# The first tile of a selective scan: first products by quads on VectorE, other order of the first broadcasts

**Trace summary.** One profiled execution on the slowest core, in us unless ns is written; L12 is line 12 of the kernel. 1 busy time (PEld: TensorE's weight loads), 2 busy tenths in 40 slices (PEclk: granted clock), 3 DMA queues, 4 the chain that ended last, 5 costly groups with the idle time before them and its releaser, 6 DMA issues.

```text
span 2466.3 us, 23889 instructions; the slowest of 8 cores (2456.5 to 2466.3 us)
## 1 busy us (share of the span) xinstructions
PE 1808.6 (73%) x6962; PEld 815.8 (33%) x6962; DVE 2250.6 (91%) x2252; ACT 1389.1 (56%) x2323; POOL 2115.7 (86%) x684
## 2 busy tenths in 40 slices
PE   1667667767767766776776676676569899799888
PEld 0212222222222222222222222222125455598777
DVE  3399999999999999999999999999969999799878
ACT  0466666666666667666676766666533222365322
POOL 1499999999999999999999999999949899666356
PEclk9788888888888888888888888888779999899899
DMA  5566777666777766677776666777610000000001
GB/s 160 94 98 114 113 104 119 109 94 100 119 109 106 118 107 95 104 121 105 110 120 97 97 111 116 104 114 117 102 48 0 0 1 0 1 14 13 10 25 45
DMA packets 123251, 205.75 MB, mean 83 GB/s; under 512 B 23792, under 2 KB 28912, under 8 KB 121968
## 3 DMA queue, kind: packets, MB, share of 16 engines
q1 hardware_dynamic: 120288, 202.72, 50.0%
q10 hardware_dynamic: 2832, 1.49, 0.3%
HBM read 13.29 MB, written 4.19 MB: 7 GB/s over the span
## 4 chain that ended last, share of the span: by engine, by line
POOL 37%; issue 16%; DVE 15%; PE 15%; DMA 7%; ACT 5%; SPq 3%; ACTq 1%; POOLq 0%; DVEq 0%
POOL arena L1003 18%; PE bank L424 15%; POOL arena L1013 7%; DMA arena<-arena 6%; POOL over L1022 5%; SPq L365 3%; DVE v_part L1303 3%; POOL arena L994 3%; DVE arena L1174 3%; POOL over L1025 3%; DVE arena L1166 2%; ACT bank L728 2%; POOL over L1028 1%; DVE arena L1313 1%; ACT L733 1%
## 5 line engine op out<-in xcount | busy, mean ns | idle before, releaser
L1166 DVE TENSOR_TENSOR_SCAN arena<-bank,state,arena 128x512 f32<-128x512 f32 x1024 | 1225.8, 1263 | 58.2 <-issue 46.4
L1003 POOL TENSOR_TENSOR arena<-arena 128x2048 f32<-128x2048 f32 x256 | 1154.3, 4542 | 10.2 <-DMA arena<-arena 10.2
L728 ACT ACTIVATE bank<-arena,a_neg 128x512 f32<-128x512 f32 x1024 | 700.4, 688 | 545.0 <-DVE arena L1166 539.8
L424 PE MATMUL bank<-arena,w_early 128*128 128x512 f32 x960 | 526.4, 671 | 77.5 <-ACT arena L781 34.0
L424 PE MATMUL bank<-arena,w_c 128*128 128x512 f32 x704 | 406.6, 714 | 153.9 <-DVE arena L1182 152.0
L424 PE MATMUL bank<-arena,sum_sel 128*32 128x512 f32 x2048 | 317.3, 708 | 252.9 <-DVE arena L1174 249.7
L1013 POOL TENSOR_TENSOR arena<-arena 128x2048 f32<-128x2048 f32 x96 | 434.0, 4521 | 66.0 <-ACT state L717 66.0
L1174 DVE TENSOR_TENSOR arena<-arena,bank 128x2048 f32<-128x2048 f32 x160 | 362.8, 2267 | 16.0 <-PE bank L424 15.9
L424 PEld LDWEIGHTS bank<-arena,w_early 128*128 128x128 f32 x960 | 188.8, 212 | 422.4 <-issue 361.7
L424 PEld LDWEIGHTS bank<-arena,w_c 128*128 128x128 f32 x704 | 159.2, 232 | 360.1 <-DVE arena L1182 184.2
L424 PE MATMUL bank<-v_part,w_hl 128*128 128x256 f32 x1728 | 227.7, 292 | 22.0 <-DVE v_part L1303 19.4
(11 more groups left out here) (136 smaller groups left out, 1911.8 us busy)
## 6 DMA issues: line engine op xcount, KB each, us to landing
arena<-arena SPq DMA_DIRECT2D x512, 256.0 KB, 4.7
arena<-arena SPq DMA_DIRECT2D x768, 64.0 KB, 4.0
xres<-in_x SPq DMA_DIRECT2D x8, 1024.0 KB, 12.7
out<-arena SPq DMA_DIRECT2D x16, 256.0 KB, 2.0
arena<-over SPq DMA_DIRECT2D x32, 64.0 KB
arena<-in_w SPq DMA_DIRECT2D x2, 576.0 KB, 5.8
arena<-in_t_rot SPq DMA_DIRECT2D x1, 1024.0 KB, 6.9
arena<-in_conv_rows ACTq DMA_DIRECT2D x1, 512.0 KB
```

Of the source, the lines that this page charges most:

```text
L424: return pe.matmul(dst, lhs, rhs, start=start, stop=stop)
L728: act.activation(da_ps[i % DA_BANKS][:, :], delta_rep[h][:, d, :], ACT.Exp, scale=a_neg[:, QUADS * k + d:QUADS * k + d + 1]).then_inc(S["d ...
L1003: pool.tensor_tensor(chain[q % X_BUFS], du_rep[h], b_sb[g].unsqueeze(1).broadcast_to([C, QUADS, T]), ALU.mult).then_inc(S["drive_ready"], 1)
L1166: dve.tensor_tensor_scan(x, da_ps[i % DA_BANKS][:, :], x, state[:, QUADS * k + d:QUADS * k + d + 1], ALU.mult, ALU.add).then_inc(S["scan_r ...
```

**Starting point.**

- time, median of 3 runs: 2466.22 us (2464.56 to 2528.82)
- profiled execution, its own time: 2468.09 us
- its span, slowest core (8 cores: 2456.5 to 2466.3): 2466.3 us
- VectorE busy: 2250.6 us (91%)
- GpSimd busy: 2115.7 us (86%)
- TensorE busy: 1808.6 us (73%)
- ScalarE busy: 1389.1 us (56%)
- GpSimd's share of the chain that ended last: 37%
- SyncE's queue and DMA in that chain: 3% and 7%

**Task.**

```python
delta = jax.nn.softplus(dt @ W_dt.T + b_dt)
A = -jnp.exp(A_log)
def step(h, xs):
    d_t, B_t, C_t, u_t = xs
    dA = jnp.exp(d_t[..., None] * A)
    h = dA * h + (d_t * u_t)[..., None] * B_t[:, None, :]
    y = jnp.einsum('bdn,bn->bd', h, C_t)
    return (h, y)
x = x + layer0(gn(x)); x = x + layer1(gn(x)); x = x + layer2(gn(x)); x = x + layer3(gn(x))
```

**Patch.** In tile 0 VectorE multiplies the first half of du itself, right after the first half of delta; SyncE issues the replicas of delta and du for half 0 in turns, quad by quad, with a semaphore for each quad; and VectorE makes unit 0's product with B, quad by quad, ahead of each scan. GpSimd so makes 255 drives and begins with unit 1. B's rows for unit 1 are spread right behind unit 0's, ahead of the replicas, and not after them. TensorE broadcasts C for unit 0 at the step of delta, 5 steps earlier. VectorE's small preparations (`prepare`) move from before the seventh block of statistics to behind the first group norm. Counts of the semaphores follow.

```diff
+            def replicate_first():
+                for d in range(QUADS):
+                    for src, dst, ready, signal in ((delta, delta_rep, "delta0_ready", delta_first),
+                                                    (du, du_rep, "du0_ready", du_first)):
+                        sp.wait_ge(S[ready], 1)
+                        part = src[32 * d:32 * (d + 1), 0, :].unsqueeze(1).broadcast_to([32, STATES, T])
+                        sp.dma_start(dst[0][:, d, :], part).then_inc(signal[d], 16)
...
+                    if g == 1 and w == AT["b0"]:
+                        spread(b_sb[1], 0, B_ROW + 1, b_in[1])
+                    if t is not None and (t or g != 1):
...
+                    if t == 0 and h == 0:
+                        replicate_first()
+                    elif t is not None:
...
-                if q is not None and not on_pool(q):
+                if q and not on_pool(q):
                     bcast_c(q)
...
+                if w == AT["delta"]:
+                    bcast_c(0)
...
-                    pool.tensor_tensor(du, delta, u[t % U_BUFS], ALU.mult).then_inc(S["du_ready"], 1)
+                    lo = int(t == 0)
+                    pool.tensor_tensor(du[:, lo:HALVES, :], delta[:, lo:HALVES, :], u[t % U_BUFS][:, lo:HALVES, :],
+                                       ALU.mult).then_inc(S["du_ready"], 1)
                 q = unit(w + 2)
-                if q is not None:
+                if q:
...
             for k in range(8):
-                if k == 6:
-                    prepare()
...
+            prepare()
+
             def scan(q, d):
                 k = q % UNITS
                 i = QUADS * q + d
+                if q == 0:
+                    dve.wait_ge(b_in[0], spread_done)
+                    dve.wait_ge(du_first[d], 16)
+                    dve.tensor_tensor(chain[0][:, d, :], du_rep[0][:, d, :], b_sb[0], ALU.mult).then_inc(S["drive0_ready"], 1)
+                    dve.wait_ge(S["drive0_ready"], d + 1)
                 dve.wait_ge(S["da_ready"], i + 1)
...
                         a = dve.tensor_tensor(delta[:, h, :], mid_ps[h][:, :], tmp[:, h, :], ALU.add)
+                        if t == 0 and h == 0:
+                            a.then_inc(S["delta0_ready"], 1)
+                            dve.wait_ge(S["delta0_ready"], 1)
+                            dve.tensor_tensor(du[:, 0, :], delta[:, 0, :], u[0][:, 0, :], ALU.mult).then_inc(S["du0_ready"], 1)
```

More of the change, by code:

```diff
@@ L305, in build @@
             xc_ready z_ready u_ready zs_ready xdbl_ready dts_ready dt_ready abs_done relu_done exp_done
-            sp_ready delta_ready du_ready skip_done cbc_ready drive_ready da_ready
+            sp_ready delta0_ready du0_ready drive0_ready delta_ready du_ready skip_done cbc_ready drive_ready da_ready
             scan_ready st_saved prod_ready pprod_ready sums_done gate_done proj_ready x0_upd
@@ L318, in build @@
         b_in, c_in = [sem(f"b_in{g}") for g in range(GROUPS)], {g: sem(f"c_in{g}") for g in c_sb}
+        delta_first, du_first = ([sem(f"{n}_first{d}") for d in range(QUADS)] for n in ("delta", "du"))
         stored = [sem(f"stored{p}") for p in range(2)]
@@ L346, in build, with replicated @@
         rep_done, spread_done = 16 * QUADS, 16 * STATES
+        def replicated(h, n):
+            return rep_done * (n - 1 if h == 0 else n)
         block = ctx.enter_context(nc.Block())
@@ L374, in _ @@
                     t = tile_at(w, f"b{g}")
-                    if t is not None:
+                    if g == 1 and w == AT["b0"]:
+                        spread(b_sb[1], 0, B_ROW + 1, b_in[1])
+                    if t is not None and (t or g != 1):
                         sp.wait_ge(S["dts_ready"], t + 1)
+                        if t == 1 and g == 0:
+                            sp.wait_ge(S["drive0_ready"], QUADS)
                         if t:
-                            sp.wait_ge(S["drive_ready"], UNITS * (t - 1) + GROUPS + g + 1)
+                            sp.wait_ge(S["drive_ready"], UNITS * (t - 1) + GROUPS + g)
                         spread(b_sb[g], t, B_ROW + g, b_in[g])
@@ L395, in _ @@
                         if t:
-                            sp.wait_ge(S["drive_ready"], UNITS * (t - 1) + GROUPS * (h + 1))
+                            sp.wait_ge(S["drive_ready"], UNITS * (t - 1) + GROUPS * (h + 1) - 1)
                         replicate(t, h, du, du_rep, du_in)
@@ L439, in _ @@
             group_norm(0)
-            pe.wait_ge(S["prep_dve"], D_CONV + 2)
             pe.wait_ge(S["prep_pool"], 3)
@@ L710, in _ @@
             group_norm(0)
-            act.wait_ge(S["prep_dve"], D_CONV + 2)
             act.wait_ge(S["prep_pool"], 3)
@@ L724, in decay @@
                 h = k // GROUPS
-                act.wait_ge(delta_in[h], rep_done * (t + 1))
+                if i < QUADS:
+                    act.wait_ge(delta_first[d], 16)
+                else:
+                    act.wait_ge(delta_in[h], replicated(h, t + 1))
                 if i >= DA_BANKS:
@@ L733, in gates @@
                 act.preload_act_table_set(SILU)
+                if t == 0:
+                    act.wait_ge(S["prep_dve"], D_CONV + 2)
                 if t >= U_BUFS:
@@ L790, in after_decay @@
                     if t:
-                        act.wait_ge(du_in[n], rep_done * t)
+                        act.wait_ge(du_in[n], replicated(n, t))
+                    if t == 1 and n == 0:
+                        for d in range(QUADS):
+                            act.wait_ge(du_first[d], 16)
                     act.wait_ge(S["dt_ready"], HALVES * t + n + 1)
@@ L999, in _ @@
                     pool.wait_ge(b_in[g], spread_done * (t + 1))
-                    pool.wait_ge(du_in[h], rep_done * (t + 1))
+                    pool.wait_ge(du_in[h], replicated(h, t + 1))
+                    if q == 1:
+                        for d in range(QUADS):
+                            pool.wait_ge(du_first[d], 16)
                     if q >= X_BUFS:
@@ L1076, in prepare @@
                 dve.wait_ge(S["prep_pe"], 1)
-                dve.memset(eps_gn, 1e-5)
                 dve.tensor_copy(x_bias, bank[2][:, 0:2])
@@ L1097, in prepare @@
                 dve.memset(xn[:, 0:D_CONV - 1], 0.0)
+            dve.wait_ge(S["weights_in"], loaded)
+            dve.memset(eps_gn, 1e-5)
             for k in range(8):
-                if k == 6:
-                    prepare()
                 dve.wait_ge(x_first[k], 16)
@@ L1153, in _ @@
             dve.tensor_scalar(neg_mean, gmean, -1.0, None, ALU.mult).then_inc(S["neg_ready"], 1)
-            done = S["prep_dve"]
-            dve.wait_ge(S["prep_pe"], 1)
+            prepare()
             def scan(q, d):
@@ L1159, in scan @@
                 i = QUADS * q + d
+                if q == 0:
[3 more added lines that the diff above has]
+                    dve.wait_ge(S["drive0_ready"], d + 1)
                 dve.wait_ge(S["da_ready"], i + 1)
-                if d == 0:
-                    dve.wait_ge(S["drive_ready"], q + 1)
+                if q and d == 0:
+                    dve.wait_ge(S["drive_ready"], q)
                     if q >= UNITS:
@@ L1186, in after_scan @@
                     dve.wait_ge(S["sp_ready"], t + 1)
+                    if t == 1:
+                        for n in range(QUADS):
+                            dve.wait_ge(delta_first[n], 16)
                     for h in range(HALVES):
                         if t:
-                            dve.wait_ge(delta_in[h], rep_done * t)
+                            dve.wait_ge(delta_in[h], replicated(h, t))
                         a = dve.tensor_tensor(delta[:, h, :], mid_ps[h][:, :], tmp[:, h, :], ALU.add)
+                        if t == 0 and h == 0:
+                            a.then_inc(S["delta0_ready"], 1)
+                            dve.wait_ge(S["delta0_ready"], 1)
+                            dve.tensor_tensor(du[:, 0, :], delta[:, 0, :], u[0][:, 0, :], ALU.mult).then_inc(S["du0_ready"], 1)
                     a.then_inc(S["delta_ready"], 1)
```

**Estimate beforehand.** GpSimd was taken to set the pace through layer 0. A 9 us gain less a 1 to 2 us DMA wait left 7.5 us, plus 0.3: 2466.2 - 7.8 = 2458.4 us; predicted 2458.5 us, range 2453 to 2463.5 us.

**After the run.** The edit hardly moved the run time (-0.2%).

| | before | changed |
|---|---|---|
| time, median of 17 runs each | 2467.31 us (2464.56 to 2547.05) | 2463.07 us (2458.77 to 2544.35) |
| ratio to before | | 0.998, 95% interval 0.9972 to 0.9989 |
| span of the profiled execution, slowest core | 2466.3 us | 2461.1 us |
| GpSimd busy | 2115.7 us | 2108.6 us |

In some executions of either kernel the cores of one die, or of both, show a lower clock and the time is longer; the ratio leaves these out, the medians don't. The ratio stands for 2.7 to 6.9 us less, about 4.9 us; 7.8 us were forecast.

What follows compares the result with a forecast made beforehand.

Steps and rivals of the forecast that it cites:

- The main cause of the gain: Tile 0, GpSimd: unit 0's drive of 4.5 us is removed, and the first read-out ends 9 us earlier.
- That the gain lasts: Layer 0 after tile 0: whatever GpSimd gains in tile 0 stays to the end, and nothing later gets cheaper.
- unit 0's scans would end near 96 us: Tile 0, VectorE: unit 0's scans end near 96 us, and ScalarE does tile 1's SiLU from there.
- near 107: Tile 0: GpSimd's three drives end near 107 us, against 112, and unit 1 is scanned near 107 us.
- half 1's replicas would hold the drive of unit 4 back: Tile 0, GpSimd: the drive waits for these DMAs and starts near 113.5 us, taking back 1 to 2 us.
- the wait for TensorE before VectorE's first read-out: Tile 0, VectorE: C's broadcast no longer comes behind tile 1's SiLU, so this 4.97 us goes.
- the moved preparations: VectorE's preparations, moved by the change: perhaps 0.3 us gained.
- 7.5 were forecast: Tile 0, GpSimd: 7.5 us left of the 9 us gain after the DMA wait before unit 4's drive.

**Why the prediction was right in direction and range, and too large.**

**The main cause of the gain was predicted.** It is that GpSimd, which sets the pace of layer 0 (busy 1598 of the 1660 us from 130 to 1790 us), begins its steady sequence earlier in tile 0, because VectorE makes unit 0's product. VectorE is as busy there (1602 us), but the change gives it more work in tile 0 alone. A drive is GpSimd's product of du and B for a unit, a read-out its product with C. Counted from VectorE's statistics aggregate, which ends the first statistics, GpSimd's first read-out started at 69.57 us before and at 63.82 us in the changed kernel (mean of 8 cores). With unit 0's product put back on GpSimd and all else kept it started at 67.7 us, and the time was that of the kernel before (ratio 1.0004, 0.9992 to 1.0015). Two thirds of the 5.75 us hang on this one move. It is the traces that show this, and not the times: the changed kernel's own ratio was 0.998 in one set of runs and 0.9999 in another. The other 1.9 us came from the rest, mostly from C's early broadcast, which was worth 1.0 us when it alone was put back.

**That the gain lasts was right.** GpSimd's later gaps are as before, 1.80 us where there were 1.79, and 5.5 us of the 5.75 were left at its last read-out of layer 0.

**Wrong: that unit 0's scans would end near 96 us.** They ended at 99.7 us. The forecast had no price for VectorE's product and GpSimd's drive running at the same time, and so took the fourth quad product at its plain length. Measured on the slowest core:

- GpSimd's first drive ran from 93.33 us for 4.51 us, to 97.84.
- The product was issued at 94.00 and ended at 98.40 us. It took 4.40 us, where the three before it, with GpSimd idle, took about 0.67.
- GpSimd's second drive, from 97.8 us, took 4.95 us; the third took 4.53.

This view is the trace of single instructions, the first and the second drive of the changed kernel:

```profile
L1035 POOL TENSOR_TENSOR arena<-arena x1: 4514/4514/4514, 93.3 to 93.3; 128x2048 f32<-128x2048 f32 x1
...
L1035 POOL TENSOR_TENSOR arena<-arena x1: 4950/4950/4950, 97.8 to 97.8; 128x2048 f32<-128x2048 f32 x1
```

So VectorE stood until GpSimd's drive was over, and GpSimd's next one then took some 0.4 us longer. On all 8 cores the product was issued 0.4 to 0.8 us after the drive and ended 0.5 to 0.6 us behind it.

GpSimd's drive was released by the last replica at 93.33 us. VectorE was at that moment in the scan of the third quad, until 94.08 us, and could issue the product only then: by less than a microsecond the long one came first. Nor was it a replica that kept VectorE from beginning earlier: its first quad product followed a product of tile 1's norm, which had waited 6.37 us for ScalarE, and without the stall the scans would have ended near 96 us (94.00 + 0.67 + 1.28, an estimate). Whether another order on VectorE would have avoided it was not tried.

The scan ended 3.7 us late, ScalarE's SiLU stage for tile 1 behind it, and GpSimd's first read-out came at 110.81 us, not near 107.

When GpSimd was made to wait for the four products, the product took 0.67 us on all cores, GpSimd's first read-out came 2.3 us earlier although its first drive came 1.4 us later, and the ratio to before was 0.9976 (0.9967 to 0.9986). GpSimd's first three drives then took 13.47 us together, where they had taken 13.92. That interval overlaps the changed kernel's (0.9972 to 0.9989), so the traces show the stall, and the times don't show its price. That the DMAs in flight stretch the product is ruled out by the same run, as they were unchanged.

The Trainium skill, "SBUF — State Buffer", section "Who interferes with whom", says that a VectorE instruction with two inputs in SBUF contends with a GpSimd instruction that reads SBUF, and that the second to issue blocks fully until the first is done. By that rule, the trace agrees: 4.40 us and an end 0.56 us behind the drive's. The scans and VectorE's read-outs take one input from PSUM. The scans kept 1.2 to 1.3 us and the read-outs about 2.3 us beside GpSimd's drives, in both kernels.

**Wrong here: that half 1's replicas would hold the drive of unit 4 back.** Their issue ended at 110.06 us, where 110 was forecast, but the late read-out came last, and the drive started at 115.28 us with no DMA wait, not at 113.5. The wait appeared only when the stall was taken away, on four cores (0.45 to 1.31 us; 0.69 on the slowest), where 1 to 2 us were forecast; there the drive came 66.4 us behind the aggregate, which is the forecast to 0.4 us (113.5 less 46.69, the start of the aggregate in the profile that the forecast was made from). The mechanism was there, smaller than forecast and hidden by the step before it.

**Right, and worth less than its length: the wait for TensorE before VectorE's first read-out.** The forecast said that the 4.97 us would go, without a term of its own for them, and they went. With the broadcast of C put back, 3.94 us of wait returned on the slowest core, but GpSimd's read-out moved by only 1.0 us, since the scan behind it waits for ScalarE's stage anyway.

**Left out: the wait that came with the moved preparations.** The forecast had a gain of 0.3 us for them and no term for this wait. VectorE's statistics now stand behind the landing of all weights. They ran back to back from about 26.5 us, where they had kept up with x from 7 to 9 us on, with pauses. With that wait taken out, the aggregate came 0.7 us earlier in the mean of 8 cores (43.63 against 44.33 us) and 0.4 us on the latest core, in one execution of each. Three other runs with the wait had means of 44.0, 44.3 and 44.7 us, so the size is uncertain. What the moved preparations gave by themselves no run shows, so the sign of the whole term is open.

**The sum as measured:** the drive of unit 4 started 68.3 us behind the aggregate where it had been 74.04, about 5.75 us earlier, and 7.5 were forecast. At the front, the wait costs 0.4 to 0.7 us where 0.3 were to be gained. Together that is an estimate of 5.2 us, without what the moved preparations gave, beside 4.9 us by the ratio. The time lies only just inside the range: the median of 2463.07 us is 0.4 us from its end, and the repeat on a second chip, 2465.84 us, was outside it.

**Open:** on a second chip the changed kernel's ratio was 0.9999 (0.9988 to 1.001), although its first read-out came at the same 63.83 us. GpSimd's waits for ScalarE from 130 to 1790 us were 66.5 us there in the mean of 8 cores and 61.4 in the first profile; on the slowest cores they were 70.3 and 61.6, at a mean granted clock of 0.84 and 0.85. They were also longer, 63.7 us, on that chip without the wait for the weights. Whether the change has a part in that was not settled, and of the kernel before there is no trace from that chip, so the gain is certain in tile 0, and in the whole time it is small and was not the same in both sets of runs.

**What to carry to other kernels.**

Work moved from GpSimd to VectorE can still collide with GpSimd if both inputs lie in SBUF, as 4.40 us in place of 0.67 showed here: look at what GpSimd starts in the same microsecond, and let the short product go first, even by one more wait. A wait that vanishes from a profile is worth only what the next one behind it leaves, here 1 us of 4. And when small work is moved on an engine, check what waits moved with it: here a memset brought the wait for all weights in front of the statistics.

**What was not expected of the hardware.**

- A 128x512 product of two SBUF tensors on VectorE took 0.67 us beside an idle GpSimd and 4.29 to 4.65 us when issued within a GpSimd product of 4.5 us, on all 8 cores. GpSimd's following product was 0.44 us longer (4.95 against 4.51).
- The same program gained 0.2% in one set of runs and nothing in another (0.998 and 0.9999, intervals that meet only at 0.9988 to 0.9989). Between the two profiles of it, the difference up to the end of layer 0 lay in 31 gaps of GpSimd, on the slowest core 2.0 us each in one and 2.3 us in the other, at a mean granted clock of TensorE that differed by 0.01.
